# Node attention in a twelve-layer decoder: query and key projections per pair of heads, spread through DRAM, and the order of weighing, turning and scoring

## The chip, the cores and the metric

The kernel runs on one core of a Trainium2 chip. The metric is the device time of one execution in microseconds (us); lower is better. The engines are PE (TensorE: matmuls, with PEld for its weight loads), DVE (VectorE), ACT (ScalarE), POOL (GpSimd) and SP (SyncE, which here only issues DMAs). SBUF is the on-chip memory with 128 partitions; PSUM holds what PE writes.

## What is computed

The reference is a decoder of twelve layers over 4 sequences of 256 rows of 128 features (1024 rows in all). The change touches the first, "node attention": 16 query heads of 64 features, 4 key/value heads, each shared by a group of 4 query heads, and 4 nodes per head. Every row chooses 2 of the 4 nodes by routing logits. A row's rotary position within a node is the number of earlier rows that chose it.

```python
q = (x @ wq).reshape(B, N, H, D).transpose(0, 2, 1, 3)
k = (x @ wk).reshape(B, N, KV, D).transpose(0, 2, 1, 3)
v = (x @ wv).reshape(B, N, KV, D).transpose(0, 2, 1, 3)
...
pos = jnp.cumsum(m_i, axis=2) - m_i
...
for n in range(K_NODES):
    p = pos[..., n]
    c = cos_c[p]
    s = sin_c[p]
    qr = q * c + _rotate_half(q) * s
    kr = k * c + _rotate_half(k) * s
    scores = jnp.einsum('bhid,bhjd->bhij', qr, kr) * SCALE
    mk = member[..., n][:, :, None, :]
    scores = jnp.where(causal[None, None] & mk, scores, NEG)
    probs = jax.nn.softmax(scores, axis=-1)
    outs.append(jnp.einsum('bhij,bhjd->bhid', probs, v))
```

For each row the outputs of its two chosen nodes are mixed by a softmax of their logits, and `@ wo` closes the layer.

## The kernel before

The layer is three functions in a row. `l0_attn_route` computes routing logits and values on PE, ranks the nodes on DVE, and lets SP issue the loads of all later weights (`load_rest`). `l0_attn_turn_routes` turns the choices into rows per head and node. `l0_attn_heads` does the attention itself: 64 steps, step s being head h = s // 4 and sequence (batch) b = s % 4.

**Layout.** A head's 64 features are cut into two halves of 32, and each half is laid out once for each of the 4 nodes: 4 nodes x 32 frequencies = 128 partitions, with an axis of 2 for the halves. All four nodes of a head so lie in one 128-row operand, with their own rotation angles. The copies per node are made before the kernel by repeating columns of the weights (`heads_by_half`), so that a projection comes out with every node's rows filled.

**A step.** `project_q` (L900) projects the query of one step into the PSUM tile `projected`. DVE rotates it: `rotate_q` multiplies by the sines (L1089, to `q_part` in SBUF) and by the cosines (L1092, to `q_rot` in PSUM) and combines them (L1095, L1096); `pick_slots` (L1101) spreads it over the two choices into `q_slots`. POOL rotates the keys the same way (`rotate_k`, L1152 to L1155) from `k_both`, which ACT fills by `copy_k` (L988) from key projections (L892), once per group of 4 heads. PE scores (`score`, L914, L919, L926), DVE finds the row maximum (L1107), ACT takes exponents (L1017), DVE forms the shares (L1113, L1114), ACT scales the first choice (L1027), DVE adds the second (`combine`, L1120). PE turns the probabilities (`turn`, L936), ACT copies them (L1034), PE weighs the values (`weigh`, L945, L947), ACT copies the result out (L1040).

**Angles.** Once a head ACT multiplies the positions by the frequencies (`turns`, L999, in step b=1 for the head after next), POOL rounds and reduces them (L1159 after its key rotation of b=0, L1162 after that of b=1), ACT folds them (L1004, in b=3) and takes the two sines (L1008, L1009, in b=0 for the next head).

**Order.** Each engine runs its own list in order; what stands in it is written out by hand in the loops over s, and semaphores join the lists. On DVE a step is: maximum of s, rotation of s+2, shares of s, picking of s+2, combining of s. `q_rot` and `projected` exist once; `scores`, `k_rot`, `q_slots` and `probs` twice. POOL rotates keys of step s as soon as the scores of s-2 are done. SP's list holds, per head, four loads of positions, four of chosen masks, one of query weights (L830) and four small masks, each behind a wait that frees its buffer.

## Time and profile before

| | us |
|---|---|
| median of 3 runs | 1808.72 |
| lowest and highest run | 1808.31, 1809.87 |
| span of the profiled execution | 1812.4 |

The profiled execution's own time is its span, from the first to the last instruction. Over that span PE is busy 75%, DVE 57%, ACT 42%, POOL 25%. A row of the trace gives a start, a duration, the engine, the line of the kernel, the operation, the tile written and the tiles read, and in brackets how long the engine stood idle before it and what ended that.

### The profile page before, as it was taken

The page shows a single profiled execution, that of the slowest core. Times are in us where ns is not written, and L with a number is a line of the kernel's source. Part 1 is how long each engine was busy: PE and PEld are TensorE (multiplying, and loading weights), DVE is VectorE, ACT ScalarE, POOL GpSimd, SP SyncE. Part 2 cuts the span into 40 slices and gives each one's busy share as a digit, 9 for nine tenths or more (in the row PEclk, how much of TensorE's full clock was granted, in tenths as well). Part 3 has the DMA queues.
Part 4 walks back from the last instruction along what each step waited for, and adds up shares of the span by engine and source line. Part 5 has one row for each costly group of instructions (what it writes and reads, how often), then busy time and mean ns, then how long its engine had stood idle before and what let it go on. Part 6 is the DMA issues. An engine that isn't in the chain of part 4 may idle for free. (4 is left out here: it accounts for less than half of the span.)

```text
span 1812.4 us, 24939 instructions
## 1 busy us (share of the span) xinstructions
PE 1352.5 (75%) x8843; PEld 1032.9 (57%) x8843; DVE 1024.9 (57%) x2251; ACT 760.7 (42%) x1667; POOL 450.9 (25%) x428
## 2 busy tenths in 40 slices
PE   5898888888776896774673984748756878868885
PEld 3676666677644564551453973545643765644762
DVE  4777777777345576224556536543455828426634
ACT  4577767867222564222231222004213325735451
POOL 2787877787111000110101311000001010000000
PEclk7989898999877898796786986869967988989897
DMA  6011111110010100440001510000020002000100
GB/s 235 24 43 44 32 34 44 35 31 16 1 60 1 35 1 1 144 121 0 1 14 61 187 60 1 1 0 1 1 92 0 1 1 45 2 1 18 28 1 12
DMA packets 30553, 64.72 MB, mean 36 GB/s; under 512 B 5536, under 2 KB 16928, under 8 KB 29920
## 3 DMA queue, kind: packets, MB, share of 16 engines
q1 hardware_dynamic: 29408, 60.91, 10.8%
q0 software_dynamic: 1024, 2.23, 0.5%
q8 instruction: 72, 1.18, 0.3%
q14 instruction: 49, 0.40, 0.1%
HBM read 54.94 MB, written 4.13 MB: 33 GB/s over the span
## 5 line engine op out<-in xcount | busy, mean ns | idle before, releaser
L188 POOL TENSOR_TENSOR rstd<-spread,minus_half 128x4 f32<-128x4 f32 x36 | 36.9, 1024 | 981.9 <-DVE spread L170 981.9
L926 PE MATMUL l0h_scores<-l0h_k_rot,l0h_q_slots 128*128 128x128 f32 (+1 forms) x1024 | 207.5, 354 | 0.0
L926 PEld LDWEIGHTS l0h_scores<-l0h_k_rot,l0h_q_slots 128*128 128x128 f32 x1024 | 172.9, 212 | 14.4
L1017 ACT ACTIVATE l0h_scores<-l0h_scores,l0h_top 128x128 f32<-128x128 f32 (+1 forms) x256 | 100.9, 395 | 13.4 <-DVE l0h_top L1107 13.2
L1152 POOL TENSOR_TENSOR l0h_k_part<-large_weights,l0h_sines 128x512 f32<-128x512 f32 x64 | 81.2, 1269 | 72.0 <-PE l0h_scores L926 34.8
L900 PE MATMUL l0h_projected<-XT,l0h_wq 128*128 128x256 f32 x256 | 69.8, 396 | 19.7 <-ACT large_weights L988 17.0
L1153 POOL TENSOR_TENSOR l0h_k_rot<-large_weights,l0h_cosines 128x512 f32<-128x512 f32 x64 | 81.0, 1266 | 0.0
L1101 DVE TENSOR_TENSOR l0h_q_slots<-l0h_q_rot,l0h_chosen 128x1024 f32<-128x1024 f32 x64 | 78.3, 1224 | 0.5 <-issue 0.3
L1027 ACT ACTIVATE l0h_probs<-l0h_scores,l0h_share 128x128 f32<-128x128 f32 (+1 forms) x128 | 46.9, 417 | 55.6 <-DVE l0h_share L1114 55.6
L1477 ACT ACTIVATE l0n_probs<-l0n_scores,l0n_top 128x256 f32<-128x256 f32 x128 | 53.9, 483 | 38.9 <-DVE l0n_top L1508 38.8
L1107 DVE TENSOR_REDUCE l0h_top<-l0h_scores 128x2 f32<-128x256 f32 (+1 forms) x128 | 65.1, 546 | 8.0 <-PE l0h_scores L926 8.0
L900 PEld LDWEIGHTS l0h_projected<-XT,l0h_wq 128*128 128x128 f32 x256 | 44.8, 195 | 35.2 <-ACT large_weights L988 27.7
L1089 DVE TENSOR_TENSOR l0h_q_part<-l0h_projected,l0h_sines 128x512 f32<-128x512 f32 x64 | 43.9, 686 | 35.4 <-PE l0h_projected L900 35.4
L914 PE MATMUL l0h_scores<-l0h_key_masks,l0h_query_picks 4*128 4x128 bf16 (+1 forms) x256 | 26.9, 260 | 40.1 <-DVE l0h_probs L1120 40.1
L1159 POOL TENSOR_SCALAR l0h_sines<-l0h_cosines 128x1024 f32<-128x1024 f32 x14 | 50.9, 3632 | 18.7 <-ACT l0h_cosines L999 18.7
L1017 ACT ACTIVATION_READ_ACCUMULATOR l0h_scores<-l0h_scores,l0h_top 128x1 f32 x256 | 53.1, 208 | 0.0
L1154 POOL TENSOR_TENSOR l0h_k_rot<-l0h_k_rot,l0h_k_part 128x256 f32<-128x256 f32 x64 | 46.6, 728 | 5.0
L1120 DVE SCALAR_TENSOR_TENSOR l0h_probs<-l0h_scores,l0h_share,l0h_probs 128x128 f32<-128x128 f32 (+1 forms) x128 | 47.1, 408 | 0.9 <-ACT l0h_probs L1027 0.9
L2154 POOL DMA_INDIRECT l1e_rows<-l1f_rows,l1e_token_int x16 | 25.6, 1603 | 85.9 <-DVE l1e_token_int L2264 85.3
L1155 POOL TENSOR_TENSOR l0h_k_rot<-l0h_k_rot,l0h_k_part 128x256 f32<-128x256 f32 x64 | 46.6, 728 | 0.0
L1508 DVE TENSOR_REDUCE l0n_top<-l0n_scores 128x4 f32<-128x1024 f32 x32 | 39.1, 1223 | 10.8 <-PE l0n_scores L1429 10.5
L1092 DVE TENSOR_TENSOR l0h_q_rot<-l0h_projected,l0h_cosines 128x512 f32<-128x512 f32 x64 | 44.0, 688 | 0.0
(769 smaller groups left out, 3582.4 us busy)
## 6 DMA issues: line engine op xcount, KB each, us to landing
l1e_experts<-in_l_experts SPq DMA_DIRECT2D x16, 768.0 KB
l0e_experts<-in_l_experts SPq DMA_DIRECT2D x15, 578.0 KB
l0h_chosen<-l0h_chosen_dram SPq DMA_DIRECT2D x64, 128.0 KB, 2.9
small_weights<-in_w_l_ffn SPq DMA_DIRECT2D x1, 4016.0 KB, 12.8
l0h_pos<-l0h_pos_dram SPq DMA_DIRECT2D x56, 64.0 KB, 2.0
large_weights<-in_w_l_xattn SPq DMA_DIRECT2D x1, 2632.0 KB, 9.2
l3f_late<-l3f_values SPq DMA_DIRECT2D x2, 1040.0 KB, 7.0
l0h_wq<-in_l_wq SPq DMA_DIRECT2D x16, 128.0 KB, 2.8
```

Of the source, the lines that this page charges most:

```text
L900: mm = nc.tensor.matmul(out[:, part * S:(part + 1) * S], wq[:, h % 2, part * P:(part + 1) * P], k.XT[:, b * S:(b + 1) * S], start=True, st ...
L926: mm = nc.tensor.matmul(at[:, slot], q_slots[:, s % 2, slot, part, i * P:(i + 1) * P], k_rot[:, s % 2, part, 0:KEYS[i][1]], start=False, s ...
L1017: last = nc.scalar.activation(one, one, ACT.Exp, bias=top[:, s % 2, i, slot:slot + 1], accum_out=total[:, s % 2, i, slot:slot + 1])
L1027: nc.scalar.activation(prob(s, i), unit(scores, s, i)[:, 0], ACT.Copy, scale=share[:, s % 2, i, 0:1]).then_inc(scaled, 1)
L1101: nc.vector.tensor_tensor(q_slots[:, s % 2], bc(q_rot[:].unsqueeze(1), [P, CHOICES, 2, S]), chosen_of(s), ALU.mult).then_inc(slots_ready, 1)
L1107: nc.vector.tensor_reduce(top[:, s % 2, i], unit(scores, s, i), AX.X, ALU.max, negate=True)\
L1120: last = nc.vector.scalar_tensor_tensor(prob(s, i), unit(scores, s, i)[:, 1], share[:, s % 2, i, 1:2], prob(s, i), ALU.mult, ALU.add)
L1152: nc.gpsimd.tensor_tensor(k_part[:], source, at_batch(sines, s), ALU.mult)
L1153: link(g, nc.gpsimd.tensor_tensor(k_rot[:, s % 2], source, at_batch(cosines, s), ALU.mult))
L1154: nc.gpsimd.tensor_tensor(k_rot[:, s % 2, 0], k_rot[:, s % 2, 0], k_part[:, 1], ALU.subtract)
L1159: link(g, nc.gpsimd.tensor_scalar(sines[:, h % 2], cosines[:, h % 2], ROUND, ROUND, ALU.add, ALU.subtract))
L1477: last = nc.scalar.activation(probs[:, u % 2, o, i], scores[:, u % 2, o, i], ACT.Exp, bias=top[:, u % 2, o, i:i + 1])
```

## The change

- Queries and keys are projected without the repeats, for a pair of heads at once: a 128x128 block of `wq` (or `wk`) against 512 columns of the input. The first pair of queries and the first pair of keys are projected in `l0_attn_route` ("early"), the others in the steps' list, in two halves, where `chunks` puts them. `wq` is loaded whole at the start.
- ACT copies each product to SBUF, to places of `heads_t` that are not written yet. SP stores a pair to DRAM, and loads it back per head four times, once for each node's 32 partitions: `load_queries` into the new tile `q_both`, `load_keys` into `k_both`.
- DVE rotates queries from `q_both` in place of the PSUM tile; `q_part` moves to another place in SBUF.
- PE's list: weigh s-2, turn s-1, then score s+1. ACT's list: exponents, the copies of s-1 and s-2, then scaling.
- In later layers some semaphores are shared between layers; no work moves there.

```diff
 L0A = Pack("l0_attn")
 for _key, _width in (("wv", KV0 * D0), ("wr", ROWS0), ("freq", 1), ("earlier", NODES * NODES),
-                     ("wk", KV0 * 4 * D0), ("wo", 8 * P)):
+                     ("wk", KV0 * D0), ("wo", 8 * P)):
     L0A.put(_key, _width)
...
+            wq = k.large_tail[:, 2 * N:2 * N + H0 * D0]
+            q_dram = nc.dram_tensor("l0a_q_dram", (H0, D0, N), F32, kind="Internal").ap()
+            k_dram = nc.dram_tensor("l0a_k_dram", (KV0, D0, N), F32, kind="Internal").ap()
+            q_stored, k_stored = k.sems("l0a", "q_stored k_stored")
+            shared_rows = (wq, heads_t, q_dram, k_dram, q_stored, k_stored)
...
+        early_ps = k.ps("l0r_early_ps", [P, 3, BANK], ctx)
+        early_products, early_taken = k.counted("products", "ready taken_by_scalar")
+        early_ready, early_copied = early_products.sem, early_taken.sem
+        early = [(W("wk")[:, 0:P], 6, 0), (W("wk")[:, 0:P], 6, 1), (wq[:, 0:P], 0, 0), (wq[:, 0:P], 0, 1)]
...
+                pe.wait_ge(k.loaded_projections, 32)
+                for n, (weights, _, half) in enumerate(early):
+                    if n >= 3:
+                        pe.wait_ge(early_copied, n - 2)
+                    nc.tensor.matmul(early_ps[:, n % 3, :], weights, k.XT[:, half * BANK:(half + 1) * BANK],
+                                     start=True, stop=True).then_inc(early_ready, 1)
 
             @block.sync
             def _(sp):
+                sp.dma_start(wq[:], k.dram["l0_wq"]).then_inc(k.loaded_projections, 16)
                 k.load_rest(sp)
+                sp.wait_ge(early_copied, 2)
+                sp.dma_start(k_dram[0:2].rearrange("g d n -> (g d) n"), heads_t[:, 6]).then_inc(k_stored, 16)
+                sp.wait_ge(early_copied, 4)
+                sp.dma_start(q_dram[0:2].rearrange("g d n -> (g d) n"), heads_t[:, 0]).then_inc(q_stored, 16)
 
             @block.gpsimd
...
+                for n, (_, place, half) in enumerate(early):
+                    act.wait_ge(early_ready, n + 1)
+                    nc.scalar.activation(heads_t[:, place, half * BANK:(half + 1) * BANK], early_ps[:, n % 3, :],
+                                         ACT.Copy, scale=D0 ** -0.5 if place == 6 else 1.0).then_inc(early_copied, 1)
...
+    chunks = {}
+    for pair in range(1, H0 // 2):
+        for half in range(2):
+            chunks[2 * (pair - 1) * B + half] = ("q", pair, half)
+    for half in range(2):
+        chunks[B + half] = ("k", 1, half)
+    number_of = {chunk: n for n, (_, chunk) in enumerate(sorted(chunks.items()))}
...
-        q_part = sb("q_part", [P, 2, S])
+        q_part = k.large_tail[:, 2 * N + H0 * D0:2 * N + H0 * D0 + 2 * S].rearrange("p (a s) -> p a s", a=2)
+        q_both = sb("q_both", [P, 2, 2, N])
...
-                def load_weights(h):
+                def store_queries(pair):
+                    sp.wait_ge(chunk_copied, number_of["q", pair, 1] + 1)
+                    sp.dma_start(q_dram[2 * pair:2 * pair + 2].rearrange("g d n -> (g d) n"), heads_t[:, pair])\
+                        .then_inc(q_stored, 16)
+
+                def store_keys():
+                    sp.wait_ge(chunk_copied, number_of["k", 1, 1] + 1)
+                    sp.dma_start(k_dram[2:4].rearrange("g d n -> (g d) n"), heads_t[:, 7]).then_inc(k_stored, 16)
+
+                def load_queries(h):
                     if h >= 2:
                         sp.wait_ge(q_taken, (h - 1) * B)
-                    sp.dma_start(wq[:, h % 2], k.dram["l0_wq"][h]).then_inc(wq_loaded[h % 2], 16)
+                    sp.wait_ge(q_stored, 16 * (h // 2 + 1))
+                    rows = q_dram[h].rearrange("(a f) n -> f a n", a=2)
+                    for n in range(NODES):
+                        sp.dma_start(q_both[n * FREQS:(n + 1) * FREQS, h % 2], rows).then_inc(q_loaded[h % 2], 16)
+
+                def load_keys(g, half):
+                    if g >= 1:
+                        sp.wait_ge(k_rotated, G0 * B * g - 2 + 2 * half)
+                    sp.wait_ge(k_stored, 16 * (g // 2 + 1))
+                    columns = slice(half * BANK, (half + 1) * BANK)
+                    rows = k_dram[g].rearrange("(a f) n -> f a n", a=2)[:, :, columns]
+                    for n in range(NODES):
+                        sp.dma_start(k_both[n * FREQS:(n + 1) * FREQS, :, columns], rows).then_inc(k_loaded[half], 16)
...
-                load_weights(0)
-                load_weights(1)
+                load_keys(0, 0)
+                load_queries(0)
                 sp.wait_ge(routes_stored, 48)
                 load_chosen(0)
                 load_masks(0)
+                load_keys(0, 1)
+                load_queries(1)
                 load_chosen(1)
                 load_masks(1)
                 for h in range(2, H0):
+                    if h % G0 == 1:
+                        load_keys(h // G0, 0)
                     load_positions(h)
                     load_chosen(h)
-                    load_weights(h)
+                    if h % 2 == 0:
+                        store_queries(h // 2)
+                    load_queries(h)
                     load_masks(h)
+                    if h == G0:
+                        store_keys()
+                    if h % G0 == 1:
+                        load_keys(h // G0, 1)
...
+                def project(chunk):
+                    kind, pair, half = chunk
+                    if number_of[chunk] >= 1:
+                        pe.wait_ge(chunk_copied, number_of[chunk])
+                    w = wq if kind == "q" else W("wk")
+                    nc.tensor.matmul(projected[:], w[:, pair * P:(pair + 1) * P],
+                                     k.XT[:, half * BANK:(half + 1) * BANK], start=True, stop=True)\
                         .then_inc(projected_ready, 1)
...
-                pe.wait_ge(k.loaded_projections, 16)
-                for chunk in range(4):
-                    project_k(chunk)
-                for s in range(AHEAD):
-                    project_q(s)
                 pe.wait_ge(turns_ready, 2)
-                pe.wait_ge(k_copied, 4)
                 score(0)
                 for s in range(STEPS):
-                    if s + 1 < STEPS:
-                        score(s + 1)
                     if s >= 2:
                         weigh(s - 2)
                     if s >= 1:
                         turn(s - 1)
-                    if k_chunk_at(s) is not None:
-                        project_k(4 * (s // (G0 * B) + 1) + k_chunk_at(s))
-                    if s + AHEAD < STEPS:
-                        project_q(s + AHEAD)
+                    if s + 1 < STEPS:
+                        score(s + 1)
+                    if s in chunks:
+                        project(chunks[s])
...
-                def copy_k(chunk):
-                    g, (part, half) = chunk // 4, K_CHUNKS[chunk % 4]
-                    act.wait_ge(projected_ready, place["k", chunk] + 1)
-                    if g >= 1:
-                        act.wait_ge(k_rotated, G0 * B * g - 2 + 2 * half)
-                    nc.scalar.activation(k_both[:, part, half * BANK:(half + 1) * BANK],
-                                         k_place(chunk), ACT.Copy, scale=D0 ** -0.5)\
-                        .then_inc(k_copied, 1)
+                def copy_chunk(chunk):
+                    kind, pair, half = chunk
+                    act.wait_ge(projected_ready, number_of[chunk] + 1)
+                    if kind == "q" and pair >= 6:
+                        act.wait_ge(k_stored, 32)
+                    nc.scalar.activation(heads_t[:, pair if kind == "q" else 7, half * BANK:(half + 1) * BANK],
+                                         projected[:], ACT.Copy, scale=D0 ** -0.5 if kind == "k" else 1.0)\
+                        .then_inc(chunk_copied, 1)
...
                 turns(0)
                 turns(1)
-                copy_k(0)
                 fold(0)
-                copy_k(1)
                 sines_of(0)
-                copy_k(2)
-                copy_k(3)
                 fold(1)
                 sines_of(1)
                 for s in range(STEPS):
                     h, b = step(s)
                     exponents(s)
-                    scale_first(s)
+                    if s >= 1:
+                        copy_turned(s - 1)
                     if s >= 2:
                         copy_out(s - 2)
-                    if s >= 1:
-                        copy_turned(s - 1)
-                    if k_chunk_at(s) is not None:
-                        copy_k(4 * (s // (G0 * B) + 1) + k_chunk_at(s))
+                    scale_first(s)
+                    if s - 1 in chunks:
+                        copy_chunk(chunks[s - 1])
...
-                    v.wait_ge(projected_ready, place["q", s] + 1)
+                    v.wait_ge(q_loaded[step(s)[0] % 2], 16 * NODES * (step(s)[0] // 2 + 1))
                     v.wait_ge(trig_ready, step(s)[0] + 1)
-                    source = projected[:].rearrange("p (a s) -> p a s", a=2)
+                    source = q_both[:, step(s)[0] % 2, :, of_batch(s)]
                     nc.vector.tensor_tensor(q_part[:], source, at_batch(sines, s), ALU.mult).then_inc(q_turned, 1)
                     if s >= 1:
...
-                    g.wait_ge(k_copied, 4 * (h // G0) + (2 if b < 2 else 4))
+                    g.wait_ge(k_loaded[b // 2], 16 * NODES * (h // G0 + 1))
...
-        "l0_wq": np.ascontiguousarray(heads_by_half(i["L0_attn_wq"], H0).transpose(1, 0, 2)),
+        "l0_wq": np.asarray(i["L0_attn_wq"]),
```

PE, the end of one step's list of before (scores, values, turned probabilities, projection, next scores):

```order
L926 MATMUL l0h_scores<-l0h_k_rot,l0h_q_slots 128x128 x4
L919 MATMUL l0h_scores<-masker,above 128x2x128
L926 MATMUL l0h_scores<-l0h_k_rot,l0h_q_slots 128x256 x4
L945 MATMUL l0h_out_ps<-l0h_probs_t,l0a_values 128x256
L947 MATMUL l0h_out_ps<-l0h_probs_t,l0a_values 128x128
L936 MATMUL l0h_turned<-ident,l0h_probs 128x128 x3
L900 MATMUL l0h_projected<-XT,l0h_wq 128x256 x2
L914 MATMUL l0h_scores<-l0h_key_masks,l0h_query_picks 128x128
```

The same place in the change, at a step that has a chunk to project:

```order
L958 MATMUL l0h_scores<-l0h_k_rot,l0h_q_slots 128x128 x4
L951 MATMUL l0h_scores<-masker,above 128x2x128
L958 MATMUL l0h_scores<-l0h_k_rot,l0h_q_slots 128x256 x4
L933 MATMUL l0h_projected<-XT,large_weights 128x512
L977 MATMUL l0h_out_ps<-l0h_probs_t,l0a_values 128x256
L979 MATMUL l0h_out_ps<-l0h_probs_t,l0a_values 128x128
L968 MATMUL l0h_turned<-ident,l0h_probs 128x128 x3
L946 MATMUL l0h_scores<-l0h_key_masks,l0h_query_picks 128x128
```

The query products of every step are gone, a product of 512 columns stands in 16 of the 64 steps, and what is weighed and turned between two scorings belongs to the step that follows.

DVE, from one step's maxima to the picking of slots, before, with what each instruction waits for:

```order
L1107 TENSOR_REDUCE l0h_top<-l0h_scores 128x2 [waits l0h_scores_ready] x2
L1089 TENSOR_TENSOR l0h_q_part<-l0h_projected,l0h_sines 128x512 [waits l0h_trig_ready,l0h_projected_ready]
L1092 TENSOR_TENSOR l0h_q_rot<-l0h_projected,l0h_cosines 128x512 [waits l0h_slots_ready]
L1095 TENSOR_TENSOR l0h_q_rot<-l0h_q_rot,l0h_q_part 128x256 [waits l0h_q_taken,l0h_q_turned]
L1096 TENSOR_TENSOR l0h_q_rot<-l0h_q_rot,l0h_q_part 128x256
L1113 RECIPROCAL l0h_scores<-l0h_total 128x4 [waits l0h_exp_ready]
L1114 TENSOR_TENSOR l0h_share<-l0h_scores,l0a_mix 128x4 [waits vector_chain]
L1101 TENSOR_TENSOR l0h_q_slots<-l0h_q_rot,l0h_chosen 128x1024 [waits l0h_q_rotated,l0h_chosen_loaded_0]
```

The same place in the change (`large_weights` is where `q_part` lies now):

```order
L1127 TENSOR_REDUCE l0h_top<-l0h_scores 128x2 [waits l0h_scores_ready] x2
L1109 TENSOR_TENSOR large_weights<-l0h_q_both,l0h_sines 128x512 [waits l0h_trig_ready,l0h_q_loaded_0]
L1112 TENSOR_TENSOR l0h_q_rot<-l0h_q_both,l0h_cosines 128x512 [waits l0h_slots_ready]
L1115 TENSOR_TENSOR l0h_q_rot<-l0h_q_rot,large_weights 128x256 [waits l0h_q_taken,l0h_q_turned]
L1116 TENSOR_TENSOR l0h_q_rot<-l0h_q_rot,large_weights 128x256
L1133 RECIPROCAL l0h_scores<-l0h_total 128x4 [waits l0h_exp_ready]
L1134 TENSOR_TENSOR l0h_share<-l0h_scores,l0a_mix 128x4 [waits vector_chain]
L1121 TENSOR_TENSOR l0h_q_slots<-l0h_q_rot,l0h_chosen 128x1024 [waits l0h_q_rotated,l0h_chosen_loaded_0]
```

The list keeps its order; the two products read `q_both` and wait for a DMA in place of PE.

## Rows read from the trace of the kernel before

**Rows 1.** Table of stretches: busy us of PE, PEld, DVE, ACT, POOL; clock; DMA.
```profile
51.40:469.10 417.70, 360.96 (x2100) 288.92 (x2099) 315.88 (x694) 303.91 (x861) 324.80 (x276) 0.94 0.12 33
```

**Rows 2.** Groups by line, DVE, 51.4 to 469.1: busy, mean ns, idle before.
```profile
L1107 DVE TENSOR_REDUCE l0h_top<-l0h_scores 128x2 f32<-128x256 f32 (+1 forms) x128 | 65.1, 546 | 8.0 <-PE l0h_scores L926 8.0
...
L1089 DVE TENSOR_TENSOR l0h_q_part<-l0h_projected,l0h_sines 128x512 f32<-128x512 f32 x62 | 42.5, 686 | 29.6 <-PE l0h_projected L900 29.6
...
L1113 DVE RECIPROCAL l0h_scores<-l0h_total 128x4 f32<-128x4 f32 x64 | 11.5, 179 | 56.9 <-ACT l0h_scores L1017 56.0
```

**Rows 3.** Timeline (start, duration in us), DVE, one step's maximum to the next.
```profile
455.69 1.01 DVE L1107 TENSOR_REDUCE l0h_top<-l0h_scores 128x2 f32<-128x256 f32 x2
...
460.76 0.41 DVE L1107 TENSOR_REDUCE l0h_top<-l0h_scores 128x2 f32<-128x256 f32 x1
```

**Rows 4.** Timeline, DVE, a step b=1, behind the sines.
```profile
271.51 1.01 DVE L1107 TENSOR_REDUCE l0h_top<-l0h_scores 128x2 f32<-128x256 f32 x2
...
278.62 0.19 DVE L1113 RECIPROCAL l0h_scores<-l0h_total 128x4 f32<-128x4 f32 x1 [3.98 <-ACT l0h_scores L1017]
...
280.72 0.41 DVE L1107 TENSOR_REDUCE l0h_top<-l0h_scores 128x2 f32<-128x256 f32 x1
```

**Rows 5.** Timeline, ACT, from the scaling of b=0 to the exponents of b=1.
```profile
269.83 0.73 ACT L1027 ACTIVATE l0h_probs<-l0h_scores,l0h_share 128x128 f32<-128x128 f32 x2 [1.14 <-DVE l0h_share L1114]
271.28 0.37 ACT L1040 COPY l0a_heads_t<-l0h_out_ps 64x256 f32<-64x256 f32 x1 [0.71 <-PE l0h_out_ps L947]
...
272.17 1.28 ACT L1008 ACT_TABLE_LOAD   x1
...
276.87 0.34 ACT L1017 ACTIVATE l0h_scores<-l0h_scores,l0h_top 128x128 f32<-128x128 f32 x1
```

**Rows 6.** Groups by line, PE, 51.4 to 469.1 us: the projections.
```profile
L900 PE MATMUL l0h_projected<-XT,l0h_wq 128*128 128x256 f32 x244 | 64.5, 387 | 14.0 <-ACT large_weights L988 14.0
...
L892 PE MATMUL l0h_projected<-XT,large_weights 128*128 128x512 f32 x24 | 12.3, 594 | 0.0
```

**Rows 7.** Tile view of l0h_k_rot, POOL's lines: ns min/median/max, first and last start.
```profile
L1153 POOL TENSOR_TENSOR l0h_k_rot<-large_weights,l0h_cosines x64: 1256/1266/1280, 41.1 to 455.6; 128x512 f32<-128x512 f32 x64
L1154 POOL TENSOR_TENSOR l0h_k_rot<-l0h_k_rot,l0h_k_part x64: 722/727/739, 42.5 to 456.9; 128x256 f32<-128x256 f32 x64
```

**Rows 8.** Timeline, DVE and POOL, start of the second layer's attention.
```profile
509.22 5.05 DVE L1233 TENSOR_TENSOR l0x_keys<-l0x_k_t,marks 128x1024 f32<-128x1024 f32 x4 [4.29 <-PEq L256]
509.34 1.37 POOL L1241 TENSOR_TENSOR l0x_values<-l0x_v_both,marks 128x128 f32<-128x128 f32 x1
510.66 1.20 POOL L1243 COPY l0x_values<-marks 128x16 f32<-128x16 f32 x1
...
514.28 0.40 POOL L1241 TENSOR_TENSOR l0x_values<-l0x_v_both,marks 128x128 f32<-128x128 f32 x1
```

**Rows 9.** View of line L1233: ns min/median/max, first and last start.
```profile
L1233 DVE TENSOR_TENSOR l0x_keys<-l0x_k_t,marks x4: 1209/1323/1427, 509.2 to 512.8; 128x1024 f32<-128x1024 f32 x4
```

**Rows 10.** Timeline, POOL: rounding and reducing the angles.
```profile
254.73 3.63 POOL L1159 TENSOR_SCALAR l0h_sines<-l0h_cosines 128x1024 f32<-128x1024 f32 x1
...
262.38 2.36 POOL L1162 TENSOR_TENSOR l0h_sines<-l0h_sines,l0h_cosines 128x1024 f32<-128x1024 f32 x1
```

**Rows 11.** Timeline, DVE, first steps.
```profile
41.92 0.69 DVE L1089 TENSOR_TENSOR l0h_q_part<-l0h_projected,l0h_sines 128x512 f32<-128x512 f32 x1 [5.80 <-PE l0h_projected L900]
...
51.41 0.42 DVE L1107 TENSOR_REDUCE l0h_top<-l0h_scores 128x2 f32<-128x256 f32 x1 [2.54 <-PE l0h_scores L926]
```

**Rows 12.** DMA issues: engine, count, KB each, median us from issue to landing.
```profile
l0h_chosen<-l0h_chosen_dram SPq DMA_DIRECT2D x64, 128.0 KB, 2.9
```

**Rows 13.** Timeline, PE: routing gap's end; scores ahead of and after the stall.
```profile
23.50 0.37 PE L724 MATMUL l0t_pos_ps<-l0a_before,l0a_member 128*128 128x256 bf16 x1 [6.45 <-PEq L637]
...
273.81 1.89 PE L926 MATMUL l0h_scores<-l0h_k_rot,l0h_q_slots 128*128 128x256 f32 x8
...
282.54 3.34 PE L926 MATMUL l0h_scores<-l0h_k_rot,l0h_q_slots 128*128 128x256 f32 x8
```

More of the change, by code:

```diff
@@ L704, in _ @@
                 nc.vector.tensor_tensor(mixes[:, :, 1], second[:], top[:], ALU.mult)
+        for counted in (early_products, early_taken):
+            counted.base += len(early)
         for counted, count in ((logits_ready, 1), (values_ready, 1), (shifted, 1), (exps_ready, 1)):
@@ L754, in l0_attn_turn_routes, with l0_attn_heads @@
             counted.base += count
-def l0_attn_heads(k, W, values, mix, absent_t, chosen_t, pos_t, heads_t):
+def l0_attn_heads(k, W, values, mix, absent_t, chosen_t, pos_t, wq, heads_t, q_dram, k_dram, q_stored,
+                  k_stored):
     nc = k.nc
     STEPS = H0 * B
-    AHEAD = 3
-    K_CHUNKS = [(0, 0), (1, 0), (0, 1), (1, 1)]
     KEYS = [(0, P), (BANK, S)]
     step = lambda s: divmod(s, B)
-    k_chunk_at = lambda s: s % (G0 * B) - (G0 - 1) * B if s < STEPS - G0 * B and s % (G0 * B) >= (G0 - 1) * B else None
-    ring = [("k", c) for c in range(4)] + [("q", s) for s in range(AHEAD)]
-    for s in range(STEPS):
-        if k_chunk_at(s) is not None:
-            ring.append(("k", 4 * (s // (G0 * B) + 1) + k_chunk_at(s)))
-        if s + AHEAD < STEPS:
-            ring.append(("q", s + AHEAD))
-    place = {item: n for n, item in enumerate(ring)}
+    chunks = {}
[5 more added lines that the diff above has]
+    number_of = {chunk: n for n, (_, chunk) in enumerate(sorted(chunks.items()))}
     with ExitStack() as ctx:
@@ L877, in _ @@
                 pair_of = lambda t, g: values[:, t, g // 2 * 2:g // 2 * 2 + 2].rearrange("p g d -> p (g d)")
-                def free_place(item):
-                    n = place[item]
-                    if n >= 1:
-                        kind, index = ring[n - 1]
-                        pe.wait_ge(q_taken if kind == "q" else k_copied, index + 1)
-                    return projected[:]
-                def project_k(chunk):
-                    g, (part, half) = chunk // 4, K_CHUNKS[chunk % 4]
-                    if chunk == 3:
-                        pe.wait_ge(k_copied, 1)
-                    out = free_place(("k", chunk)) if chunk >= 4 else k_place(chunk)
-                    w = W("wk")[:, (2 * g + part) * P:(2 * g + part + 1) * P]
-                    nc.tensor.matmul(out, w, k.XT[:, half * BANK:(half + 1) * BANK], start=True, stop=True)\
-                        .then_inc(projected_ready, 1)
-                def project_q(s):
-                    h, b = step(s)
-                    out = free_place(("q", s))
-                    pe.wait_ge(wq_loaded[h % 2], 16 * (h // 2 + 1))
-                    for part in range(2):
-                        mm = nc.tensor.matmul(out[:, part * S:(part + 1) * S],
-                                              wq[:, h % 2, part * P:(part + 1) * P],
-                                              k.XT[:, b * S:(b + 1) * S], start=True, stop=True)
-                    mm.then_inc(projected_ready, 1)
+                def project(chunk):
[5 more added lines that the diff above has]
+                                     k.XT[:, half * BANK:(half + 1) * BANK], start=True, stop=True)\
+                        .then_inc(projected_ready, 1)
                 def score(s):
@@ L2671, in _ @@
                     k.gchain(g, nc.gpsimd.memset(half[:], 0.5))
-                    g.wait_ge(summed, 1)
+                    g.wait_ge(summed, before + 1)
                     nc.gpsimd.tensor_tensor(norms[:], norms[:], half[:], ALU.pow).then_inc(rooted, 1)
@@ L2681, in _ @@
                     nc.vector.tensor_reduce(norms[:], squares[:], AX.X, ALU.add).then_inc(summed, 1)
[L2682 removed]
+                    v.wait_ge(rooted, before + 1)
                     link(v, nc.vector.tensor_scalar(norms[:], norms[:], 1e-12, None, ALU.max))
```

60 lines of the change are left out of this document (29 added, 31 removed).

## The prediction

> **What bounds the kernel now.** I read the table of stretches first, to see where the touched stage lies. Node attention's 64 steps run from the first row maximum at 51.41 us to the end of the last mixing of probabilities at 469.1: 417.7 of 1812.4 us [rows 1]. The reader is to see four engines there, each 73 to 86% busy and none full: PE 361, POOL 325, DVE 316, ACT 304 us. So no engine's sum is the bound; what counts is who waits for whom. The groups by line give that for DVE, which every step passes again and again [rows 2]: it waits 56.9 us for ACT's exponents, 29.6 for PE's projected queries, 8.0 for scores. Undisturbed, a step costs it 5.07 us (455.69 to 460.76) [rows 3].
>
> The timelines show the largest wait. Once a head, in its first step (batch b=0), ACT makes the next head's sines: 4.70 us from 272.17 to 276.87, two table loads in it [rows 5]. The exponents end 1.75 later; DVE stood still 3.98 us for them and starts its next step 2.10 after that, at 280.72 [rows 4].
>
> **What the change takes away.** PE loses two 128x256 query products a step; the trace splits each in two, 244 pieces in the stage, 64.5 us. It loses twelve key products (24 pieces, 12.3 us) and gets sixteen products of that size, some 16 us [rows 6]. On PE 60 us come free. Scores, weighing and turning are left, (361 - 64.5 - 12.3) / 64 = 4.4 us a step, under DVE's 5.07, so PE leaves the path and the gain is DVE's 29.6 us, not 60.
>
> Weigh and turn ahead of the scores: the turn and the scores of step s+1 wait for the same mixing of step s-1, so PE's new order delays the scores by a turn, which lies in the 0.7 us that PE has over. On ACT the two copies now stand ahead of the scaling, where ACT waited anyway: the 0.71 us of waiting for PE's weighing and the copies up to 272.17, 1.6 us in all, leave the path from the scaling to the sines [rows 5]. That turns 3.98 into about 2.4. POOL's work for the next head's angles, which ACT waits for, I let hold 0.7 of that back: 3.1.
>
> Were that all, a head would cost 4 x 5.07 + 3.1 = 23.4 us, heads 0 and 15 (no sines made in them) 20.3. The stage would be 14 x 23.4 + 2 x 20.3 = 368.2, and 49.5 us go.
>
> **What it adds: two operands in SBUF.** Before, both products that rotate a query read the projection from PSUM and only the angles from SBUF; no DVE instruction of these steps reads two SBUF tensors. POOL, which rotates the keys meanwhile, shows no disturbance: its 64 products last 1256 to 1280 ns [rows 7]. After, the queries come to SBUF by DMA, and both products (0.69 us each) read two SBUF tensors: 128 such instructions.
>
> The trace has that pairing in one other place, at 509 us [rows 8]. Four DVE products of two SBUF tensors run back to back while POOL works on small SBUF tiles. POOL's 128x128 product takes 0.40 us once DVE is done (514.28) and 1.37 beside it, and its 128x16 copy 1.20: each begins beside a DVE instruction and ends some 0.3 after that one's end, so it waits for the whole of it. DVE's four take 5.05 us, 0.21 more than four of the shortest, 1.209 [rows 9]: POOL gets in between two that stand back to back, and DVE waits in its turn. I take that for the rule of this kernel: the two never overlap, whatever their length, and they alternate. The Trainium skill, "SBUF — State Buffer", section "Who interferes with whom", has it as an exclusive lock between a DVE instruction with two SBUF inputs and a GpSimd one that reads SBUF, in which the later one "fully blocks". By that page the outcome is the schedule below; by the little that DVE itself lost in the rows, it is rival 2.
>
> POOL's instructions are long here: 1.27, 1.27, 0.73 and 0.73 for each key rotation [rows 7], and once a head 3.63 (rounding the angles) and 2.36 (reducing them) [rows 10]. One head laid out by hand, DVE's first product arriving 0.95 into each step:
> - b=2. ACT's angles end about 0.5 in; POOL, waiting for them, rounds until 4.2. DVE waits 3.3; then POOL's next product gets in between DVE's two, 1.3. 5.07 + 4.6 = 9.7.
> - b=3. The rotation that this held up is over, and POOL reduces until 2.2; DVE waits 1.25: 6.3.
> - b=0. POOL starts a rotation when scores are done, 3.85 into b=3, and ends 1.5 into b=0; DVE waits 0.55: 5.6.
> - b=1. The sines. Scaling starts 3.9 into b=0, then 0.73 + 4.70 + 1.75 + 2.10 [rows 4, 5]: 13.2 to the start of b=2, less 5.6, is 7.6. DVE's waits for POOL are hidden in it.
>
> That is 29.2 us. The light heads wait about 1 a step: 24.2. The stage: 14 x 29.2 + 2 x 24.2 = 457.2, which is 39.5 more than 417.7.
>
> Bounds. Below: POOL never gets between DVE's two, so b=2 is 8.4, a head 27.9, a light one 23.2: 437.0, +19.3. Further down, whatever the phase, what cannot overlap must add: POOL's 325 and 128 x 0.65 = 83 make 408, -10. Above: a phase in which a rotation meets both products in b=0 as well, and the sines start later for it: 31.4 and 25, 489.6, +72. I take the one laid out, since the alternation is in rows 8.
>
> **The rest.** At the start DVE waits for a projection until 41.92 and finds its first maximum at 51.41 [rows 11]. Key copies and projections leave that path, but the first four products now meet POOL's first two rotations: I take -3, between -6.5 and 0. The four early products (some 4 us) lie in PE's 6.45 us gap before 23.50 [rows 13], under DVE's ranking: 0, at most +2 if they run at the lower clock. DMAs: 1 MB of queries a head, a store a pair, 1 MB of keys a group, all on SP's queue. A pair's queries are copied by the third step of the head two before theirs and needed four steps, some 29 us, later; a store, the issues and a landing take about 9, each set at the 2.9 us of the chosen masks [rows 12]. Hidden; without that cover a pair costs up to 9. The edits in later layers share semaphores and move no work: 0.
>
> **Sum.** +39.5 - 3 = +36.5. The profiled execution spans 1812.4, 3.7 above the median of the runs, 1808.72; I put the difference on the median: **1845**.
>
> **Rivals.**
> 1. No exclusion for POOL's long instructions: -49.5 - 6.5 = **1753**, faster. It decides if DVE's rotating products (L1109, L1112 of the new code) stay at 0.69 us. For it: in rows 8 DVE itself lost only 0.21 in all. Against: POOL lost the whole DVE instruction there. Chance 0.10.
> 2. Exclusion in small pieces: each of 128 products loses up to 0.21, 27 us on DVE: **1780**. Chance 0.08.
> 3. TensorE's clock. After the stall that ended at 280.8, eight matmuls of the scores take 3.34 us where they took 1.89 [rows 13]: the lower of its two levels. After the change PE is busy 17.6 of 29.2 us. Held there throughout, its 4.4 us a step become 7.8, b=3 and b=0 too: 32.9 a head, 31.2 a light one, 523: +105 - 3 = **1911**. Against: the stage's mean clock is 0.94 in spite of a stall in each head [rows 1]. Chance 0.05.
> 4. The freed wait comes back as a wait for queries out of DRAM: seven pairs, up to 9 us each, **1845 to 1908**. SP has four steps: chance 0.03.
> 5. The exclusion holds, but the phases fall well and the stage comes out near its 408 to 420: **1796 to 1808**, hardly a change. Chance 0.08, half of it faster.
>
> **Numbers.** 0.66 for the forecast's own case (1821 to 1881). Faster 0.22 (rivals 1 and 2, half of 5), same 0.03, slower 0.75; 0.2%, 3.6 us, is about what a measurement of this kernel can tell. The range 1785 to 1885 leaves out rivals 1 to 3 and the top of 4.
>
> **What would show it.** In the new profile L1109 has a mean well above 0.69 us and a maximum over 3.5, just after L1023; POOL's L1173 has a mean of about 1.6 where 1.27 was; the Sin tables (L1032) are loaded 29 us apart; no wait on l0h_projected is left on DVE. The forecast is wrong if L1109 and L1112 stay at 0.69 (rivals 1 or 2), or if heads are 29 us long with those short and the matmuls long (rival 3).

## The result, and the profile after

The changed kernel takes 1823.95 us, median of 4 runs (1822.37 to 1828.45), against 1809.3 of the kernel before beside it: a ratio of 1.0083, 95% interval 1.0069 to 1.0097. It is slower by some 15 us. The profiled execution spans 1822.7.

The difference lies in the stage. It now runs from 51.20 to 484.20, 433.0 us where it took 417.7, and its start is where it was ([rows 1, 11]: 51.41). What follows it, where no work was moved, took 1338.5 us in this profiled execution and 1343.3 in the one before, so the two spans differ by 10.3 only. In the table of stretches DVE has gone from 316 to 387 busy us and POOL from 325 to 364, PE from 361 to 340, its granted clock from 0.94 to 0.89 (columns as in [rows 1]):

```profile
51.20:484.20 433.00, 340.02 (x1861) 265.02 (x1859) 387.00 (x695) 301.96 (x865) 364.52 (x276) 0.89 0.32 80
```

The groups by line of DVE in that stretch answer to [rows 2] (busy, mean ns, idle before):

```profile
L1112 DVE TENSOR_TENSOR l0h_q_rot<-l0h_q_both,l0h_cosines 128x512 f32<-128x512 f32 x62 | 90.8, 1464 | 0.0
...
L1109 DVE TENSOR_TENSOR large_weights<-l0h_q_both,l0h_sines 128x512 f32<-128x512 f32 x62 | 68.0, 1097 | 0.0
L1127 DVE TENSOR_REDUCE l0h_top<-l0h_scores 128x2 f32<-128x256 f32 (+1 forms) x128 | 65.5, 547 | 8.2 <-PE l0h_scores L958 8.2
...
L1133 DVE RECIPROCAL l0h_scores<-l0h_total 128x4 f32<-128x4 f32 x64 | 11.4, 178 | 27.2 <-ACT l0h_scores L1041 27.2
```

The two rotating products went from 0.69 to 1.10 and 1.46 us, 73.7 us more in all. The wait for projections, 29.6, is gone, and the wait for exponents fell from 56.9 to 27.2. DVE's busy time grew by 71.1, its idle time shrank from 101.8 (417.7 - 315.9) to 46.0 (433.0 - 387.0): the stage grew by the difference, 15.3.

POOL pays too. In the tile view of `l0h_k_rot` the second product (L1173, at most 1.28 us before) reaches 1.74, and the first combination (L1174, 0.73 before) has a median of 1.05 [rows 7]:

```profile
L1173 POOL TENSOR_TENSOR l0h_k_rot<-large_weights,l0h_cosines x64: 1257/1274/1736, 40.2 to 469.3; 128x512 f32<-128x512 f32 x64
L1174 POOL TENSOR_TENSOR l0h_k_rot<-l0h_k_rot,l0h_k_part x64: 723/1054/1215, 41.5 to 470.6; 128x256 f32<-128x256 f32 x64
```

One head, steps b=2, b=3 and the start of b=0, on the timelines of DVE and POOL (start and duration in us):

```profile
285.69 0.69 DVE L1109 TENSOR_TENSOR large_weights<-l0h_q_both,l0h_sines 128x512 f32<-128x512 f32 x1
286.29 1.53 DVE L1112 TENSOR_TENSOR l0h_q_rot<-l0h_q_both,l0h_cosines 128x512 f32<-128x512 f32 x1
...
292.29 1.35 DVE L1109 TENSOR_TENSOR large_weights<-l0h_q_both,l0h_sines 128x512 f32<-128x512 f32 x1
293.56 1.76 DVE L1112 TENSOR_TENSOR l0h_q_rot<-l0h_q_both,l0h_cosines 128x512 f32<-128x512 f32 x1
...
299.11 1.56 DVE L1109 TENSOR_TENSOR large_weights<-l0h_q_both,l0h_sines 128x512 f32<-128x512 f32 x1
300.59 1.75 DVE L1112 TENSOR_TENSOR l0h_q_rot<-l0h_q_both,l0h_cosines 128x512 f32<-128x512 f32 x1
```

```profile
285.77 4.09 POOL L1179 TENSOR_SCALAR l0h_sines<-l0h_cosines 128x1024 f32<-128x1024 f32 x1 [0.54 <-ACT l0h_cosines L1023]
291.82 1.26 POOL L1172 TENSOR_TENSOR l0h_k_part<-large_weights,l0h_sines 128x512 f32<-128x512 f32 x1 [1.96 <-PE l0h_scores L958]
293.05 1.71 POOL L1173 TENSOR_TENSOR l0h_k_rot<-large_weights,l0h_cosines 128x512 f32<-128x512 f32 x1
294.84 1.06 POOL L1174 TENSOR_TENSOR l0h_k_rot<-l0h_k_rot,l0h_k_part 128x256 f32<-128x256 f32 x1
...
296.54 2.35 POOL L1182 TENSOR_TENSOR l0h_sines<-l0h_sines,l0h_cosines 128x1024 f32<-128x1024 f32 x1
298.85 1.27 POOL L1172 TENSOR_TENSOR l0h_k_part<-large_weights,l0h_sines 128x512 f32<-128x512 f32 x1
```

Read from 291.82 on, the two take strict turns: POOL's product runs to 293.08, DVE's L1109 (started 292.29) ends at 293.64 after it, POOL's L1173 (started 293.05) takes 0.45 longer and ends at 294.76, DVE's L1112 ends at 295.32, POOL's L1174 after that at 295.90. The rounding (285.77) is different: it waits for L1109, then L1112 ends at 287.82 while the rounding goes on until 289.86. Two more places on the same timelines, DVE first: at 78 us a reduction of two tensors, at 147 us a rounding under way.

```profile
78.56 2.85 DVE L1112 TENSOR_TENSOR l0h_q_rot<-l0h_q_both,l0h_cosines 128x512 f32<-128x512 f32 x1
...
147.62 1.11 DVE L1109 TENSOR_TENSOR large_weights<-l0h_q_both,l0h_sines 128x512 f32<-128x512 f32 x1
148.65 0.69 DVE L1112 TENSOR_TENSOR l0h_q_rot<-l0h_q_both,l0h_cosines 128x512 f32<-128x512 f32 x1
```

```profile
78.01 2.84 POOL L1182 TENSOR_TENSOR l0h_sines<-l0h_sines,l0h_cosines 128x1024 f32<-128x1024 f32 x1
...
147.14 3.64 POOL L1179 TENSOR_SCALAR l0h_sines<-l0h_cosines 128x1024 f32<-128x1024 f32 x1
```

L1109 starts 0.48 into the rounding and loses 0.42: free at 0.90. L1112, beside the same rounding, loses nothing. The reduction shuts L1112 out until its end, 2.85 us. That is the only product over 2 us; 25 of the 128 are under 0.75. The longest L1109 is 1.67 us (ns min/median/max):

```profile
L1109 DVE TENSOR_TENSOR large_weights<-l0h_q_both,l0h_sines x64: 680/1028/1673, 43.0 to 470.8; 128x512 f32<-128x512 f32 x64
```

The figure for the rounding repeats: in six heads L1109 starts 0.13 to 0.48 into it and is free at 0.89 or 0.90 each time. It is reckoned as the product's end less its usual 0.69 us; by that reckoning a two-tensor instruction lets DVE go some 0.14 us ahead of its own end, so it is good to about that much.

### The profile page after: what moved, and what is told of

It is laid out like the page before. It is cut to its first block and busy times, and to the rows that moved or that the text cites. A ratio compares the mean times of both kernels' runs of the same rounds, so it can differ in the third digit from the quotient of the medians.

```text
span 1822.7 us, 24486 instructions
## 1 busy us (share of the span) xinstructions
PE 1324.8 (73%) x8595; PEld 1004.8 (55%) x8595; DVE 1097.2 (60%) x2251; ACT 758.4 (42%) x1671; POOL 491.4 (27%) x428
## 3 DMA queue, kind: packets, MB, share of 16 engines
q0 software_dynamic: 1024, 2.23, 0.5%
## 5 line engine op out<-in xcount | busy, mean ns | idle before, releaser
L958 PE MATMUL l0h_scores<-l0h_k_rot,l0h_q_slots 128*128 128x128 f32 (+1 forms) x1024 | 217.8, 366 | 0.9 <-DVE l0h_q_slots L1121 0.9
L958 PEld LDWEIGHTS l0h_scores<-l0h_k_rot,l0h_q_slots 128*128 128x128 f32 x1024 | 182.2, 223 | 17.2 <-issue 1.2
L1173 POOL TENSOR_TENSOR l0h_k_rot<-large_weights,l0h_cosines 128x512 f32<-128x512 f32 x64 | 94.9, 1483 | 0.0
L1112 DVE TENSOR_TENSOR l0h_q_rot<-l0h_q_both,l0h_cosines 128x512 f32<-128x512 f32 x64 | 93.2, 1456 | 0.0
L968 PE MATMUL l0h_turned<-ident,l0h_probs 128*128 128x128 f32 x192 | 38.2, 313 | 52.5 <-DVE l0h_probs L1140 52.3
L1109 DVE TENSOR_TENSOR large_weights<-l0h_q_both,l0h_sines 128x512 f32<-128x512 f32 x64 | 69.7, 1090 | 6.9 <-DMA l0h_q_both<-l0a_q_dram 6.9
L1174 POOL TENSOR_TENSOR l0h_k_rot<-l0h_k_rot,l0h_k_part 128x256 f32<-128x256 f32 x64 | 61.2, 956 | 5.0
L968 PEld LDWEIGHTS l0h_turned<-ident,l0h_probs 128*128 128x128 f32 x192 | 23.6, 155 | 61.4 <-DVE l0h_probs L1140 61.4
L977 PE MATMUL l0h_out_ps<-l0h_probs_t,l0a_values 128*128 128x256 f32 x128 | 42.7, 418 | 20.1 <-ACT l0a_heads_t L1064 20.1
L1175 POOL TENSOR_TENSOR l0h_k_rot<-l0h_k_rot,l0h_k_part 128x256 f32<-128x256 f32 x64 | 54.4, 849 | 0.0
```

Of the source, the lines that this page charges most:

```text
L958: mm = nc.tensor.matmul(at[:, slot], q_slots[:, s % 2, slot, part, i * P:(i + 1) * P], k_rot[:, s % 2, part, 0:KEYS[i][1]], start=False, s ...
L968: mm = nc.tensor.transpose(turned[:, x * P:(x + 1) * P], probs[:, s % 2, x * P:(x + 1) * P], k.ident[:])
L1109: nc.vector.tensor_tensor(q_part[:], source, at_batch(sines, s), ALU.mult).then_inc(q_turned, 1)
L1112: nc.vector.tensor_tensor(q_rot[:], source, at_batch(cosines, s), ALU.mult).then_inc(q_taken, 1)
L1173: link(g, nc.gpsimd.tensor_tensor(k_rot[:, s % 2], source, at_batch(cosines, s), ALU.mult))
L1174: nc.gpsimd.tensor_tensor(k_rot[:, s % 2, 0], k_rot[:, s % 2, 0], k_part[:, 1], ALU.subtract)
```

## The experiments

Ten kernels, each timed beside the kernel before (medians; the ratio to the kernel before with its interval in brackets). The edits are shortened: indices and links between instructions are left out.

**no_pair**: how much is the pair of SBUF operands?

```diff
 def rotate_q(s):
-    source = q_both[:, step(s)[0] % 2, :, of_batch(s)]
+    source = q_rot[:]
...
+nc.vector.memset(q_rot[:], 1.0)   # once, ahead of the steps
```

> The changed kernel, but the two rotating products of the queries read the last step's rotated queries in PSUM in place of the loaded ones in SBUF; loads and waits stay, the output is of other numbers. Theory (the exclusion between DVE's two SBUF operands and POOL is all that costs): both products are back at 0.69 us, POOL's four at 1.27, 1.27, 0.73, 0.73, the stage at 368 to 390 us and the time at 1755 to 1780. Rival (with the exclusion gone DVE meets ACT's exponents or PE's scores, which it hid): stage above 410, time above 1800.

1793.07 (0.9917, 0.9894 to 0.9940): 31 us under the changed kernel, but 13 short of the theory's upper end; neither side's figures hold. In the groups by line both products are back at 0.69 and POOL's four at 1.27, 1.27, 0.73 and 0.73; what remains is in DVE's wait for exponents and ACT's wait for POOL's reduced angles (the absolute values, L1028):

```profile
L1109 DVE TENSOR_TENSOR large_weights<-l0h_q_rot,l0h_sines 128x512 f32<-128x512 f32 x62 | 42.4, 683 | 0.0
L1133 DVE RECIPROCAL l0h_scores<-l0h_total 128x4 f32<-128x4 f32 x64 | 11.5, 180 | 58.6 <-ACT l0h_scores L1041 58.6
```

```profile
L1028 ACT ACTIVATE l0h_cosines<-l0h_sines 128x1024 f32<-128x1024 f32 x14 | 14.8, 1058 | 37.2 <-POOL l0h_sines L1183 37.2
```

ACT waited 2.9 us there in the kernel before, 37.2 now: the heads are shorter, POOL's work is not, and the exponents of b=0 queue behind that wait.

**old_order** and **no_pair_old_order**: the changed kernel and no_pair with the order of before. **before_new_order**: the kernel before with the new order alone.

```diff
 # PE, new order (old_order takes it back)
-if s + 1 < STEPS: score(s + 1)
 if s >= 2: weigh(s - 2)
 if s >= 1: turn(s - 1)
+if s + 1 < STEPS: score(s + 1)
 # ACT
 exponents(s)
-scale_first(s)
-if s >= 2: copy_out(s - 2)
 if s >= 1: copy_turned(s - 1)
+if s >= 2: copy_out(s - 2)
+scale_first(s)
```

> The changed kernel with the order of before on PE (scores, weigh, turn) and on ACT (scaling, copy out, copy turned). Theory (the new order ends the sines 0.9 to 1.6 us earlier in each of 14 heads): 13 to 22 us slower than the changed kernel, 1837 to 1846, and step b=1 longer than its 7.6. Rival (the order is hidden behind the waits for POOL): within 4 us of 1824.

1833.32 (1.0145, 1.0106 to 1.0183): 9.4 slower than the changed kernel, between the two. Step b=1 is longer, as expected: 8.45 us on the mean of heads 1 to 14, against 7.6.

> The kernel before with the new order alone, on PE and ACT; queries and keys are projected as before. Theory (the order alone shortens the stall behind the sines by 0.9 to 1.6 us a head): 1787 to 1797. Rival (PE, still with the projections, hands over scores a turn and a weighing later, and DVE's 29.6 us of waiting for projections grows): 1809 or slower.

1790.44 (0.9904, 0.9874 to 0.9934): as the theory had it, and the fastest kernel that does all the work, 19 us under the kernel before and 33 under the changed one.

> The run no_pair (products of the last step's rotated queries in PSUM; output of other numbers) with the order of before on PE and ACT. Theory (the order is worth some 10 to 19 us whether or not the two operands exclude POOL, and freeing PE from the projections by itself is worth little): 1803 to 1812. Rival (with PE free of projections the order is worth nothing, and the freed 29.6 us of waiting for them are what counts): within 4 us of no_pair's 1793.

1802.25 (0.9958, 0.9944 to 0.9972). Nearly as the theory had it; the order is worth 9 here. The six kernels together (medians, us):

| | old order | new order |
|---|---|---|
| products per step from PSUM, as before | 1809 | 1790 |
| spread through DRAM, rotating products read PSUM | 1802 | 1793 |
| spread through DRAM, rotating products read SBUF | 1833 | 1824 |

The pair costs 31 in either order. The order gives 19, 9 and 9. Freeing PE of the projections gives 7 in the old order and nothing in the new.

Why nothing: the 14.0 us that DVE still waits for projections in before_new_order are gone in no_pair, but they come back as other waits. The groups by line of DVE over the stage, before_new_order first:

```profile
L1107 DVE TENSOR_REDUCE l0h_top<-l0h_scores 128x2 f32<-128x256 f32 (+1 forms) x128 | 65.5, 550 | 9.7 <-PE l0h_scores L926 9.6
...
L1089 DVE TENSOR_TENSOR l0h_q_part<-l0h_projected,l0h_sines 128x512 f32<-128x512 f32 x62 | 42.5, 686 | 14.0 <-PE l0h_projected L900 13.9
...
L1113 DVE RECIPROCAL l0h_scores<-l0h_total 128x4 f32<-128x4 f32 x64 | 11.5, 180 | 50.7 <-ACT l0h_scores L1017 50.6
```

```profile
L1127 DVE TENSOR_REDUCE l0h_top<-l0h_scores 128x2 f32<-128x256 f32 (+1 forms) x128 | 66.0, 550 | 13.2 <-PE l0h_scores L958 13.2
```

In no_pair DVE waits 58.6 us for exponents (shown above) against 50.7, 13.2 for scores against 9.7, and 4.3 against 1.6 for the scaling of the first choice: 14.1 more. Two steps show what PE has to do with it. Tables of stretches for b=1 (the sines) and b=2 of head 8, no_pair first, before_new_order second:

```profile
257.03:264.99 7.96, 4.03 (x29) 3.04 (x27) 5.05 (x13) 7.87 (x18) 7.34 (x9) 0.91 0.00 1
264.99:271.07 6.08, 6.08 (x24) 4.12 (x25) 5.20 (x12) 4.36 (x14) 4.16 (x2) 0.55 0.26 86
```

```profile
262.72:270.35 7.63, 6.92 (x42) 5.51 (x40) 5.08 (x12) 7.54 (x17) 6.20 (x6) 1.00 0.00 1
270.35:275.43 5.08, 4.94 (x31) 4.20 (x32) 4.94 (x13) 3.50 (x13) 5.00 (x4) 1.00 0.37 131
```

With the projections PE is busy 6.92 of 7.63 us behind the sines and the granted clock stays at 1.00, the level of 2.4 GHz; without them it is busy 4.03 of 7.96, and the next step has a mean of 0.55, near the level of 1.2 GHz, and lasts 6.08 instead of 5.08. The low clock by itself does not make that step longer. PE's timeline in no_pair shows what it stood still for:

```profile
264.92 2.08 PE L933 MATMUL l0h_projected<-XT,large_weights 128*128 128x512 f32 x2 [3.93 <-ACT l0a_heads_t L1012]
```

The second half of a pair may overwrite `projected` only when ACT has copied the first half, and that copy stands in ACT's list behind the exponents and the scaling of b=1, and so behind the sines. Weighing, turning and scoring stand behind the product in PE's list. Six heads (2, 4, to 12) have this wait, 3.9 us each, and the low clock after it; their b=2 takes 5.25 to 6.29 us. That of the other eight of heads 1 to 14 takes 5.07 or 5.08, at mean clocks from 0.50 to 1.00. Among them is head 1, which waits 3.4 us for its keys but has that product still at the higher clock (1.13 us against 2.08); so b=2 is longer only where wait and low clock come together. What goes with the low clock comes a step later, when DVE waits for scores: in before_new_order, leaving out the heads with key projections (3, 7, 11), b=3 takes 5.07 us after a b=2 at 1.00, 5.5 to 5.6 after one at 0.66, and 6.6 to 7.1 after one at 0.50. In no_pair 11 of the 14 heads have a b=2 below 0.75, in before_new_order 6. That PE's idle time makes the clock fall is read from these stretches, not tried by itself, and no run takes the wait for ACT's copy away.

**before_pe_order** and **before_act_order**: the halves of the order, in the kernel before (each has one of the two hunks above).

> The kernel before with the new order on PE alone (weigh, turn, then the next scores); ACT as before. Theory (the stall behind the sines shortens because ACT's copy out no longer waits 0.71 us a head for PE's weighing, which now comes before the scores; the copies themselves still stand between scaling and sines): about half of before_new_order's 19 us, 1796 to 1802. Rival (PE's order alone makes the scores late and gives nothing): 1807 or slower.

1802.72 (0.9969, 0.9953 to 0.9986): near the theory, a little slower than its end. The size is uncertain: the runs scatter from 1799 to 1811, and in the profiled one the stage takes 414.8 us, only 2.9 under the kernel before.

> The kernel before with the new order on ACT alone (copies ahead of the scaling); PE as before. Theory (the copies now wait ahead of the scaling for PE's weighing and turning, which stand behind the next scores, some 2 to 3 us, and the scaling and with it DVE's mixing waits along in every step): 1820 or slower. Rival (the copies' 0.9 us leave the stall and PE is in time): 1796 to 1802.

1851.85 (1.0239, 1.0221 to 1.0257): 42 slower, as the theory had it. ACT's groups by line from 51 to 490 us (the stage ends at 509) show it wait 124.8 us for the turned probabilities, which PE makes behind the scores, and DVE's show its mixing wait for the scaling in turn:

```profile
L1034 ACT COPY l0h_probs_t<-l0h_turned 128x384 f32<-128x384 f32 x60 | 28.8, 481 | 124.8 <-PE l0h_turned L936 124.8
```

```profile
L1120 DVE SCALAR_TENSOR_TENSOR l0h_probs<-l0h_scores,l0h_share,l0h_probs 128x128 f32<-128x128 f32 x122 | 49.4, 415 | 73.0 <-ACT l0h_probs L1027 72.3
```

So -7 and +42 alone, -19 together: ACT's half pays only behind PE's.

**round_two_inputs** and **round_quarters**: how does POOL's rounding shut DVE out?

```diff
 # round_two_inputs (reduce_turns subtracts sines from themselves)
-nc.gpsimd.tensor_scalar(sines, cosines, ROUND, ROUND, ALU.add, ALU.subtract)
+nc.gpsimd.tensor_tensor(sines, cosines, cosines, ALU.subtract)
+nc.gpsimd.tensor_tensor(sines[0:512], cosines[0:512], cosines[0:512], ALU.subtract)
 # round_quarters
+for n in range(4):
+    part = slice(n * S, (n + 1) * S)
+    nc.gpsimd.tensor_scalar(sines[part], cosines[part], ROUND, ROUND, ALU.add, ALU.subtract)
```

> The changed kernel with POOL's rounding of a head's angles (one input tensor, 3.63 us) replaced by two products of two input tensors that last about as long (some 2.4 and 1.3 us); all angles become zero, so the output is of other numbers. Theory (POOL keeps DVE's two-operand products out for its whole length only when it reads two tensors, and 0.89 us at its start when it reads one): a product of DVE beside them takes 2 to 3 us, step b=2 grows from 5.8 to 8 to 9.5, 14 heads by 30 to 50 us: 1854 to 1874. Rival (how POOL reads makes no difference, the steps only fell well): within 5 us of 1824.

1820.01 (1.0060, 1.0043 to 1.0076), a time within the rival's 5 us. The theory's mechanism shows all the same; only its time does not follow. On the timelines of DVE and POOL:

```profile
313.44 1.90 POOL L1179 TENSOR_TENSOR l0h_sines<-l0h_cosines 128x1024 f32<-128x1024 f32 x1
...
313.58 2.30 DVE L1109 TENSOR_TENSOR large_weights<-l0h_q_both,l0h_sines 128x512 f32<-128x512 f32 x1
...
315.41 1.37 POOL L1180 TENSOR_TENSOR l0h_sines<-l0h_cosines 128x512 f32<-128x512 f32 x1
...
315.80 1.53 DVE L1112 TENSOR_TENSOR l0h_q_rot<-l0h_q_both,l0h_cosines 128x512 f32<-128x512 f32 x1
```

L1109 waits out the whole 1.90, L1112 the rest of the 1.37; 13 of the 128 products are now over 2 us. Step b=2 grows from 5.8 to 7.0 us (means of heads 1 to 14, from one step's first row maximum to the next on DVE's timeline), but b=3 shrinks from 7.1 to 6.2 and b=0 from 7.1 to 6.5: what DVE waits in one step moves it away from POOL's next rotation. The two products are also shorter than planned, 1.9 and 1.04 us where nothing delays them, so POOL has some 0.7 us a head less to do than in the changed kernel, which is part of why the time did not grow.

> The changed kernel with POOL's rounding of 1024 columns cut into four of 256. Theory (an instruction with one input tensor keeps DVE's two-operand products out only over the first quarter of its work, 0.89 of 3.63 us): each piece holds them some 0.22, no product beside it lasts over 1.6 us, and the time stays at 1818 to 1828. Rival (0.89 us is a fixed price at the start of any such instruction): pieces of 0.9 us shut DVE out almost throughout, a product beside them lasts 1.6 us or more, step b=2 grows by 1 to 3 us and the time to 1828 to 1850.

1824.40 (1.0082, 1.0066 to 1.0099), as the theory had it; the rival's long waits for the pieces are absent:

```profile
313.80 2.48 POOL L1181 TENSOR_SCALAR l0h_sines<-l0h_cosines 128x256 f32<-128x256 f32 x2
313.94 0.81 DVE L1109 TENSOR_TENSOR large_weights<-l0h_q_both,l0h_sines 128x512 f32<-128x512 f32 x1
314.67 0.69 DVE L1112 TENSOR_TENSOR l0h_q_rot<-l0h_q_both,l0h_cosines 128x512 f32<-128x512 f32 x1
```

L1109 starts 0.14 into a piece of 1.07 and loses 0.12: free at 0.26, about a quarter, as 0.90 is of 3.63. L1112 loses nothing.

**no_pair_late_fold** and **before_new_order_late_fold**: is ACT's wait for the reduced angles the next bound?

```diff
 if b == 0 and 1 <= h < H0 - 1:
+    fold(h + 1)
     sines_of(h + 1)
-if b == 3 and h + 2 < H0:
-    fold(h + 2)
```

> The run no_pair with ACT's absolute values of the next head's angles moved from the end of step b=3 to step b=0, just ahead of the sines, so that the exponents of b=0 no longer queue behind a wait for POOL's reduced angles (37.2 us in no_pair). Theory (that wait is where a good part of no_pair's missing gain went): step b=0 goes from about 6.3 to 5.1 to 5.4, b=1 grows by up to 1.06: 1775 to 1788. Rival (the wait only moves: the sines then start later by as much): within 4 us of 1793.

1787.15 (0.9886, 0.9870 to 0.9903): 6 us less, at the theory's upper end, though the interval overlaps that of no_pair a little; the stage of the profiled execution is 3.8 shorter. The wait is gone, b=0 goes from 6.5 to 5.07 as expected, b=1 grows from 7.9 to 8.6 and b=3 from 6.0 to 6.4.

> The kernel before with the new order on PE and ACT, and the same move of the absolute values (ACT waits 25.6 us there for POOL's reduced angles). Theory: the wait leaves step b=0, 1.06 comes into b=1: 1778 to 1788, the fastest of the kernels with all the work. Rival (only moved): within 4 us of 1790.

1792.70 (0.9912, 0.9896 to 0.9929): here the wait only moves. b=0 goes from 6.3 to 5.5, b=1 from 8.0 to 9.1.

## Why the forecast was wrong

The sign was right: slower, by the two rotating products. The size was not: +36.5 forecast, +15 measured. And part of what was right is luck, since the forecast holds two larger errors of opposite sign. It priced the pair of SBUF operands at 1845 - 1753 = 92 us, and no_pair gives 31; without the pair it saw the kernel at 1753, 56 under the kernel before, and no_pair is 17 under it. Point by point.

- **The exclusion.** L1109 and L1112 grew as foreseen, POOL's rotation with them, the two alternate, and taking the second SBUF operand away gives 31 us back in either order. That step held for POOL's instructions of two tensors.
- **The step that failed** is b=2 of the head laid out by hand: "rounds until 4.2. DVE waits 3.3; then POOL's next product gets in between DVE's two, 1.3. 5.07 + 4.6 = 9.7". It rested on "the two never overlap, whatever their length". The rounding reads one tensor and holds DVE for 0.9 of its 3.63 us; b=2 took 5.8, which in 14 heads is 55 us less than forecast. The sign that goes with that step failed too: L1109 was to show a maximum over 3.5 us, and its longest is 1.67. [Rows 8] could have warned only half: there a one-tensor POOL copy waits for DVE, which says nothing of how long DVE would wait for it. The Trainium skill, "SBUF — State Buffer", section "SBUF: two separate sides", has whichever of the two starts first hold the lock for its whole instruction; for two-tensor products the rows agree (POOL's of 1.26 to 2.84 us keep DVE out to their end), for the rounding they differ (0.90 of 3.63), and the measurement decides.
- **b=3 and b=0** were set too short, at 6.3 and 5.6: they took 7.1 and 7.1. With the rounding over early, POOL's rotation begins 0.5 (b=3) and 0.3 (b=0) ahead of DVE's first product and meets both, in b=0 the phase that stood as the upper bound. The products make up 1.9 of the 2.05 us over 5.07 in b=0 and 1.6 of the 2.1 in b=3; in b=3 DVE also waits 0.5 for scores. **b=1** was forecast at 7.6 and took 7.6, by luck: it was 13.2 us for b=0 and b=1 together less a b=0 of 5.6, and the two took 14.7.
- **A wait put at nothing.** In the changed kernel too PE stands still for ACT's copy of a pair's first half, 21.0 us in all, 3.6 to 3.7 in b=1 of heads 2, 4, 6, 8 and 10. Heads 2, 4, to 12, which project a pair, take 28.3 us on the mean, heads 3, 5, to 13 27.0. No run takes that wait away, so its price is not shown.
- **The sum.** A head came to 27.6 instead of 29.2, heads 0 and 15 to 25.8 and 20.3 instead of 24.2 each: 14 x 1.57 + 2.3 = 24 us of the stage, 457.2 against 433.0. Two input tensors in place of the rounding did not make 29.2 either: in round_two_inputs, with POOL's work a little shorter, the waits moved between the steps and the heads stayed at 27.3.
- **The start** was forecast at -3 and came out even: DVE's first product starts at 43.02 behind a wait of 6.85 for the queries from DRAM, where the projection let it go at 41.92 [rows 11]; its second lasts 1.75.
- **Rival 1's 1753** was itself out of reach, since no_pair takes 1793. The step that fails there is that a head would then cost 23.4; in no_pair it costs 25.8. With DVE faster, ACT waits 37.2 us for POOL's angles, and PE, relieved of some 60 us, waits 27.6 for ACT's copies and has the low clock behind the sines in 11 of 14 heads. The gain of DVE's 29.6 us came back as other waits. Rival 2, at most 0.21 us a product, is far from the 0.41 and 0.77 that were added.
- **The order** was credited with 0.9 of 3.98 us a head, 12 us; it is worth 9 here and 19 in the kernel before, through both halves together.
- **The clock** (rival 3) was not what decided: the stage's mean fell to 0.89, yet DVE waits 8.2 us for scores where it waited 8.0. Late queries (rival 4) show only at the start.

## What to carry to other kernels

Before an operand is moved from PSUM to SBUF, see what POOL does beside the instruction that reads it: here the move cost 31 us, more than the matmuls it saved were worth (7 us in the old order, nothing in the new). Time an exclusion from rows of the very pair of instructions, in both directions, since POOL's rounding, which reads one tensor, held DVE for about a quarter of its length and its two-tensor products for all of it; and do not add such waits up step by step, as a wait in one step shifts the phase of the next. When a change bundles a reordering with a new data path, time the halves: here the reordering alone (1790 us) was the better kernel.
